# Graph attention layer: tanh(hW) transposed by DMA as fp16 halves, scores one slot later

**Trace summary.** The page is one execution under the profiler, slowest core; times in us unless marked ns, Lnnn a source line. Parts: engine busy times, 40 slices in busy tenths (PEclk is TensorE's granted clock), DMA queues, the critical chain, the costliest instruction groups (busy, mean ns, idle before and its releaser), DMA issues. The chain is left out here.

```text
span 495.9 us, 12719 instructions
## 1 busy us (share of the span) xinstructions
PE 476.1 (96%) x4010; PEld 373.7 (75%) x4010; DVE 394.4 (80%) x874; ACT 312.7 (63%) x904; POOL 378.9 (76%) x781
## 2 busy tenths in 40 slices
PE   4889999999999999999999999999999999999993
PEld 2557788778877887788778877887788788878762
DVE  6527888888898888888988888888888888986674
ACT  4566676667666666676676667766766676666420
POOL 4545778888888888898888888988888888885434
PEclk9789999999999999999999999999999999999998
DMA  5551404417172442617162350717144161312021
GB/s 166 116 102 34 99 18 96 104 26 157 33 165 34 121 63 52 133 31 166 34 160 23 82 117 19 166 33 161 27 106 87 34 150 34 97 34 81 3 79 49
DMA packets 78874, 40.81 MB, mean 82 GB/s; under 512 B 61655, under 2 KB 78808, under 8 KB 78808
## 3 DMA queue, kind: packets, MB, share of 16 engines
q1 hardware_dynamic: 77846, 39.99, 35.9%
q10 hardware_dynamic: 962, 0.01, 0.1%
HBM read 14.82 MB, written 12.58 MB: 55 GB/s over the span
## 5 line engine op out<-in xcount | busy, mean ns | idle before, releaser
L720 PEld LDWEIGHTS ps_o<-uhv,Ew 128*128 128x128 f32 x1536 | 234.4, 194 | 2.8 <-issue 2.1
L720 PE MATMUL ps_o<-uhv,Ew 128*128 128x33 f32 x1536 | 230.8, 235 | 0.7 <-DVE f L581 0.5
L565 DVE SCALAR_TENSOR_TENSOR Ew<-ps_X,adj_m 128x384 f32<-128x384 f32 x256 | 128.8, 543 | 1.9 <-PE ps_X L696 1.9
L416 ACT ACTIVATE th<-ps_hv 128x384 f32<-128x384 f32 x64 | 31.4, 490 | 96.3 <-PE ps_hv L791 96.3
L360 POOL TENSOR_TENSOR o_sb<-f,xh 128x384 f32<-128x384 f32 x64 | 63.8, 997 | 15.5 <-DVE f L598 15.5
L344 POOL TENSOR_TENSOR f<-f,h 128x384 f32<-128x384 f32 x64 | 64.0, 1001 | 9.4 <-ACT h L433 4.8
L763 PE MATMUL ps_hv<-W_hi,hT 128*128 128x384 f16 x192 | 63.0, 328 | 6.5 <-DMA hT<-h_half 6.5
L364 POOL TENSOR_TENSOR xh<-x_in,h 128x384 f32<-128x384 f32 x64 | 63.9, 999 | 3.3 <-ACT h L433 3.3
L669 DVE TENSOR_TENSOR h_half<-h,h_half 128x384 f16<-128x384 f32 x64 | 58.1, 907 | 10.3 <-ACT h_half L438 10.3
L747 PE MATMUL ps_g<-W_hi,hT 128*128 128x384 f16 x192 | 63.7, 332 | 0.0
L754 PE MATMUL ps_g<-W_lo,hT 128*128 128x384 f16 x192 | 63.6, 331 | 0.0
(11 more groups left out here) (98 smaller groups left out, 1030.3 us busy)
## 6 DMA issues: line engine op xcount, KB each, us to landing
x_in<-x SPq DMA_DIRECT2D x15, 768.0 KB, 6.4
out<-o_sb SPq DMA_DIRECT2D x15, 768.0 KB, 4.8
adj_in<-adjT SPq DMA_DIRECT2D x16, 64.0 KB, 7.3
hT<-h_half SPq DMA_TRANSPOSE x64, 2.8
out<-o_sb SPq DMA_DIRECT2D x4, 192.0 KB, 1.9
W_sb<-W SPq DMA_DIRECT2D x1, 576.0 KB, 4.0
x_in<-x SPq DMA_DIRECT2D x1, 576.0 KB, 5.4
W_sb<-HwT SPq DMA_DIRECT2D x1, 576.0 KB, 6.7
```

What stands on the lines that cost most here:

```text
L565: dve.scalar_tensor_tensor(out=Ew[:, u, :].rearrange("p (a i) -> p a i", a=UG), in0=ps_X[u % 2][:, 0:UG * P].rearrange("p (a i) -> p a i", ...
L720: last = pe.matmul(ps_o[:, cols], Ew[:, u, pos * P:(pos + 1) * P], uhv[:, k % RING, cols], start=True, stop=True)
```

**Timings so far.**

| | before |
|---|---|
| time, median of 3 (lowest to highest) | 496.9 us (496.89 to 497.81) |
| profiled execution: its time, its span | 498.02 us, 495.9 us |
| busy, share of the span: PE / PE weight loads | 96% / 75% |
| busy, share of the span: DVE / ACT / POOL | 80% / 63% / 76% |
| granted TensorE clock, mean | 0.986 |
| 16 DMA engines, the main queue's share | 35.9% |
| transpose DMA of h, issue to landing | 2.8 us, one per graph |
| first bias product of two successive slots (L821), start | 300.16 and 307.26 us |
| four bf16 transposes of tables (L775) and what follows, start | 302.57 and 302.89 us |

**Computes.**

```python
h = relu(layernorm(x))                                  # 64 x 128 x 384
hw = einsum('bnd,ade->bane', h, W);  th = tanh(hw)
attn = th @ w_src + swapaxes(th @ w_dst, 2, 3)
attn = where(attn >= 0, attn, 0.2 * attn)
attn = softmax(where(~adj, -999.0, attn), axis=-1)
f = elu(einsum('banm,bame->bane', attn, hw) + b)
gate = sigmoid(h @ H_w.T + H_b)
out = x + gate * f + (1 - gate) * h
```

**Patch.**

- tanh(hW) is made twice by ACT, once in f32 and once rounded to fp16; DVE subtracts the two to get the low half, and a second transpose DMA per graph brings both halves to `thT`. The transposes on TensorE and ACT's copy out of PSUM go.
- The scores are nine fp16 products instead of three f32 ones and are made in the next slot; the tables, the mask and the attention follow one slot later (LAG 5).
- The three bf16 parts of each bias sit in row groups of their own (rows 64 to 95 and 96 to 127), so that each bias product uses 32 rows, and stand right before the outer products of row groups 0 and 1.
- Two of the three statistics operations on GpSimd are made for a pair of graphs at once; scaling U (`ucol`) moves from GpSimd to ACT; the statistics run five graphs ahead; rings hold 12 graphs instead of 8, loads and stores have three slots of four graphs.
- The order within a slot changes on DVE, ACT and GpSimd.

```diff
-RING = 8
-LAG = 4
-AHEAD = 3
+RING = 12
+NR = RING // DG
+LAG = 5
+AHEAD = 5
+G_ROW = 64
+V_ROW = 96
 # SP
+            def transpose_th(n):
+                sp.wait_ge(th_lo_ready, n + 1)
+                need(sp, sd_made, n - 2)
+                sp.dma_start_transpose(thT[:, n % 3, :, :].rearrange("p t (c i) -> p (t c) i", c=KC),
+                                       th_half[:, n % 2, :, :].rearrange("p t d -> p (t d)")).then_inc(thT_here[n % 3], 16)
+            for k in range(-2, NB + 3):
+                if live(k + 2):
+                    transpose_h(k + 2)
+                if live(k):
+                    transpose_th(k)
...
 # POOL
-                    pool.tensor_scalar(uhv[:, rl, E:H * (E + 1):E + 1], ex[:, rl, U_], WS, 0.0, ALU.mult,
-                                       ALU.add).then_inc(ucol_ready, 1)
+                if k % GB == 0 and live(n4):
+                    pool.tensor_scalar(veps[:, g, :], mv[:, g, 1:2], EPS, None, ALU.add).then_inc(pool_step, 1)
+                    pool.tensor_tensor(rstd[:, g, :], veps[:, g, :], minus_half[:, :].rearrange("p (b o) -> p b o", o=1),
+                                       ALU.pow).then_inc(pool_step, 1)
+                    for i in range(r4, r4 + GB):
+                        pool.tensor_scalar(nbias[:, i, :], mv[:, i, 0:1], rstd[:, i, :], -1.0, ALU.mult,
+                                           ALU.mult).then_inc(norm_ready, 1)
...
 # ACT
-                    act.copy(thT[:, k % 2, :], ps_T[:, 0:D]).then_inc(thT_ready, 1)
+                    act.activation(th_half[:, p0, 0, :], ps_hv[p0][:, 0:D], ACT.Tanh, scale=1.0 / WS)\
+                        .then_inc(th_hi_ready, 1)
+                    act.mul(uhv[:, rl, E:H * (E + 1):E + 1], ex[:, rl, U_], WS).then_inc(ucol_ready, 1)
...
 # DVE
+                    dve.wait_ge(th_hi_ready, n + 1)
+                    dve.tensor_tensor(th_half[:, n % 2, 1, :], th[:, n % 2, :], th_half[:, n % 2, 0, :],
+                                      ALU.subtract).then_inc(th_lo_ready, 1)
...
 # PE
-                        last = pe.transpose(ps_T[:, c * P:(c + 1) * P], th[:, p0, c * P:(c + 1) * P], ident[:, :])
+                def score(c):
+                    cols = slice(c * P, (c + 1) * P)
+                    thi, tlo = thT[:, (k - 1) % 3, 0, cols], thT[:, (k - 1) % 3, 1, cols]
+                    pe.matmul(ps_m[:, 0:NK], thi, proj_half[:, 0, c, :], start=(c == 0), stop=False)
+                    pe.matmul(ps_m[:, 0:NK], thi, proj_half[:, 1, c, :], start=False, stop=False)
+                    pe.matmul(ps_m[:, 0:NK], tlo, proj_half[:, 0, c, :], start=False, stop=False)
...
                 for c in range(KC):
+                    if live(n - 1):
+                        score(c)
                     if live(m):
                         attend(km, 3 * UG + c)
...
-                    pe.matmul(g, ones_bf[:, :], bias_tab[:, 0, :], start=False, stop=True).then_inc(gate_made, 1)
-                    pe.matmul(hv, ones_bf[:, :], bias_tab[:, 1, :], start=False, stop=True,
+                    pe.matmul(g, ones_bf[G_ROW:G_ROW + 32, :], bias_tab[G_ROW:G_ROW + 32, :], start=False, stop=True)\
+                        .then_inc(gate_made, 1)
+                    pe.matmul(hv, ones_bf[V_ROW:V_ROW + 32, :], bias_tab[V_ROW:V_ROW + 32, :], start=False, stop=True,
                               skip_group_check=True).then_inc(hvb_made, 1)
                     first_outer(km + 1, 0)
                     first_outer(km + 1, 1)
-                    for c in range(KC):
-                        pe.matmul(ps_m[:, 0:NK], thT[:, p0, c * P:(c + 1) * P], proj[:, c, :], start=(c == 0),
-                                  stop=False)
```

More of the change, by code:

```diff
@@ L54 @@
 WS = 64.0
-DEG = -200.0
+DEG = -200.0 * WS
 def build(nc, x, adjT, W, b_heads, w_src, w_dst, HwT, H_b, out):
@@ L77, in build @@
         head_rows = sb("head_rows", [P, UG])
-        minus_half = sb("minus_half", [P, 1])
+        minus_half = sb("minus_half", [P, GB])
         minus_one = sb("minus_one", [P, 1])
@@ L82, in build @@
         proj = sb("proj", [P, KC, NK])
+        proj_half = sb("proj_half", [P, 2, KC, NK], F16)
         shifts = sb("shifts", [1, NK])
@@ L90, in build @@
         bias_part = sb("bias_part", [P, 3, BC], BF16)
-        bias_tab = sb("bias_tab", [P, 2, D], BF16)
+        bias_tab = sb("bias_tab", [P, D], BF16)
         dst_w = sb("dst_w", [P, KC])
@@ L111, in build @@
         th = sb("th", [P, 2, D])
-        thT = sb("thT", [P, 2, D])
+        th_half = sb("th_half", [P, 2, 2, D], F16)
+        thT = sb("thT", [P, 3, 2, D], F16)
         gate = sb("gate", [P, RING, D])
@@ L128, in build @@
         rT = sb("rT", [P, 2, UG, GB * P], BF16)
-        ps_T = bank("ps_T")
+        ps_t = bank("ps_t")
         ps_hv = [bank("ps_hv0"), bank("ps_hv1")]
@@ L137, in build @@
         blank = rT[:, 0, 0:2, :].rearrange("p a i -> p (a i)")[:, 0:D]
-        deg_ps = ps_m[:, P:P + GB * P]
+        deg_ps = ps_t[:, 0:GB * P]
         tab_ps = deg_ps.bitcast(BF16)
-        x_here = [sem("x_here0"), sem("x_here1")]
-        adj_here = [sem("adj_here0"), sem("adj_here1")]
+        x_here = [sem("x_here0"), sem("x_here1"), sem("x_here2")]
+        adj_here = [sem("adj_here0"), sem("adj_here1"), sem("adj_here2")]
         first_x_here = sem("first_x_here")
@@ L175, in build @@
         gate_ready = sem("gate_ready")
-        thT_made = sem("thT_made")
-        thT_ready = sem("thT_ready")
+        th_hi_ready = sem("th_hi_ready")
+        th_lo_ready = sem("th_lo_ready")
+        thT_here = [sem("thT_here0"), sem("thT_here1"), sem("thT_here2")]
         sd_made = sem("sd_made")
@@ L199, in build @@
         o_ready = sem("o_ready")
-        stored = [sem("stored0"), sem("stored1")]
+        stored = [sem("stored0"), sem("stored1"), sem("stored2")]
         last_stored = sem("last_stored")
@@ L243, in load @@
                 need(sp, xh_ready, n - RING)
-                need(sp, adj_cast, (q - 1) * (DG // GB))
+                need(sp, adj_cast, (q - NR + 1) * (DG // GB))
                 g = slice(par * DG, par * DG + DG)
@@ L252, in store @@
                 sp.dma_start(o_v[q], o_sb[:, g, :]).then_inc(stored[par], 16)
[L254 removed]
+            sp.dma_start(x_in[:, 0:GB, :], x_v[0][:, 0:GB, :]).then_inc(first_x_here, 16)
             sp.dma_start(W_sb[:, 0], W.rearrange("(c p) d -> p c d", p=P)).then_inc(W_here, 16)
[L256 removed]
+            sp.dma_start(x_in[:, GB:DG, :], x_v[0][:, GB:DG, :]).then_inc(x_here[0], 16)
             sp.dma_start(W_sb[:, 1], HwT.rearrange("(c p) d -> p c d", p=P)).then_inc(H_here, 16)
@@ L260, in _ @@
             sp.dma_start(shifts_tab[0:3, :], shifts_part[:, :, :]).then_inc(shifts_here, 16)
-            sp.wait_ge(bias_step, 5)
-            for j in range(3):
-                sp.dma_start(bias_tab[j:j + 1, :, :], bias_part[:, j, :]).then_inc(bias_tab_here, 16)
             def transpose_h(n):
@@ L269, in transpose_h @@
                                        h_half[:, n % 2, :, :].rearrange("p t d -> p (t d)")).then_inc(hT_here[n % 3], 16)
[L271 to L280, removed]
@@ L281, in _, with place_biases @@
-            store(NQ - 2, NQ % 2, (NQ - 1) * DG)
+            def place_biases():
+                sp.wait_ge(bias_step, 5)
+                for w in range(2):
+                    for j in range(3):
+                        row = G_ROW + 32 * w + j
+                        sp.dma_start(bias_tab[row:row + 1, :], bias_part[w * BR:w * BR + BR, j, :])\
+                            .then_inc(bias_tab_here, 16)
+            def transpose_th(n):
[3 more added lines that the diff above has]
+                                       th_half[:, n % 2, :, :].rearrange("p t d -> p (t d)")).then_inc(thT_here[n % 3], 16)
@@ new lines, in _ @@
+            load(1, 1, 2 * DG)
+            for k in range(-2, NB + 3):
[3 more added lines that the diff above has]
+                    transpose_th(k)
+                if k == -2:
+                    place_biases()
+                if k % DG == 3 and (k + 9) // DG < NQ:
+                    q = (k + 9) // DG
+                    load(q, q % NR, (q + 1) * DG)
+                if k % DG == 2 and k >= 10:
+                    q = (k - 10) // DG
+                    store(q, q % NR, (q + 1) * DG)
@@ L283, in _ @@
             for b in range(DG):
                 sp.wait_ge(o_ready, NB - DG + b + 1)
-                sp.dma_start(o_v[NQ - 1][:, b:b + 1, :], o_sb[:, RING - DG + b:RING - DG + b + 1, :])\
+                sp.dma_start(o_v[NQ - 1][:, b:b + 1, :], o_sb[:, (NB - DG + b) % RING:(NB - DG + b) % RING + 1, :])\
                     .then_inc(last_stored, 16)
-            for par in range(2):
-                sp.wait_ge(stored[par], 16 * ((NQ - par) // 2))
+            for par in range(NR):
+                sp.wait_ge(stored[par], 16 * len(range(par, NQ - 1, NR)))
@@ L319, in slot @@
                 n = k
-                n1, n2, n3 = n + 1, n + 2, n + 3
-                r2, r3 = (k + 2) % RING, (k + 3) % RING
```

(201 more changed lines are left out.)

53 lines of the change are left out of this document (2 added, 51 removed).

**Outcome.** The edit cost 18.7% of the run time.

The changed kernel takes 590.07 us (median of 4, 589.28 to 592.41) against 497.36 us before: a ratio of 1.187, 95% interval 1.183 to 1.191. The prediction of 479 us, with 498 us as its upper bound, was wrong.

The account below looks back on a forecast made before the run. DVE was to bound the slot at 6.75 us with small waits, against 7.10 us before: 64 x 0.35 us = 22 us less, some 4 us given back by lag and start, so 479 us, range 458 to 498.

Parts of the forecast that it names:

- GpSimd loses some 0.9 us of small operations per slot and ACT gains about 0.3 us; neither becomes the limit: GpSimd and ACT in each slot: 0.9 us less and 0.3 us more work, so neither engine was expected to limit the slot.
- small waits: In each mid-kernel slot: waits were allowed for only as small ones within a DVE-bound slot of 6.75 us.
- TensorE's saving: TensorE per slot: transposes 0.44, scores 0.16, bias and outer products 0.28, together 0.9 us less, so 6.2 us.
- DVE as the new limit: DVE per slot: one more subtraction adds 0.5 to 0.9 us to 6.1 us, so it needs 6.6 to 7.0 us.
- The rival that was named: DVE and GpSimd block each other in three long subtractions; slot 7.15 us, time 504 us; chance of slower 0.17.
- The start and the drain: At the kernel's ends: one more slot of lag and a longer start give back some 4 us.
- The second transpose DMA: Transpose DMA in each slot: its 2.8 us fit in the whole slot it has to land in.

**Why the prediction was wrong.**

**The main cause.** The changed kernel is slower because GpSimd's list was reordered: in every second slot the statistics of a pair of graphs stand ahead of the difference that DVE's gate needs, and they wait up to 6.9 us for DVE's aggregation. The difference then starts 3.4 to 4.1 us after its input is ready, against 0.4 us in those slots before the change. The gate, the division and the scaling of hW stand behind it, TensorE stands still for up to 1.87 us at the end of such a slot, and its clock falls again and again, to 0.835 over the run. With the difference put back ahead of the statistics, and nothing else changed, the kernel took 489.24 us instead of 590.07 us (497.41 us before the change).

**What the loss is made of.** From the first to the last start of the line that begins each slot on TensorE, a span of 63 slots: 444.6 us before the change (14.0 to 458.6), 427.3 us with the difference ahead of the statistics (16.1 to 443.4), 465.0 us with the late difference but with idle products in TensorE's pauses (15.3 to 480.3), 528.4 us in the changed kernel (15.3 to 543.7). So the rest of the change gains 17.3 us over these slots, and the late difference costs 37.7 us by waiting and 63.4 us by the clock. Seven idle products take about 1.1 us, more than the 0.87 us pause of every other slot, so some us of the 37.7 are likely theirs, and the clock's share, if anything, is larger. The changed kernel's own slots at full clock agree: 6.95 and 8.07 us for a pair, against 6.91 and 6.96 us with the difference ahead, so 1.15 us for a pair, some 36 us in 31 pairs (an estimate).

**"GpSimd loses some 0.9 us of small operations per slot and ACT gains about 0.3 us; neither becomes the limit": the step that failed.** The forecast judged GpSimd by busy time. That fell about as forecast, from 378.9 to 327.4 us, 0.8 us per slot. But the change also moved operations within GpSimd's list, and an engine that works in order passes a wait on to all that stands behind it. GpSimd was idle for 140.2 us in sum in front of the statistics, for about a third of that while the difference behind them was ready. The forecast allowed only for "small waits" in a slot of 6.75 us. The two kernels showed the new order, and the list of DVE showed that the aggregation comes after the ELU for which the difference waits; the two were not laid side by side.

**The clock was left out.** No term of the forecast allowed it to fall. Before, TensorE had no pause in the middle and the granted clock was 0.986; with pauses of up to 1.9 us it was 0.835 over the run. After one such pause it was 0.58 over the next 9.3 us, a stretch mostly at the lower of the two levels of 1.2 and 2.4 GHz; in the slot after another it stayed at 1.00. Taking work from TensorE opened the pauses: its work at full clock is 6.1 to 6.2 us in slots of 6.9 to 8.1 us. The Trainium skill, page "TensorE: Matmul & The Clock Gate", section "A second HAM failure mode: psum-queue depth-cycling", describes a kernel in which short, frequent pauses between groups of products make the clock swing between both levels. The trace agrees: pauses of 1.87 us in slots of about 8 us did it here.

**TensorE's saving: right.** Forecast 6.2 us per slot, measured 6.09 and 6.21 us busy in two slots at full clock, against 7.10 us before.

**DVE as the new limit: wrong.** The extra subtraction was forecast to bring DVE to 6.6 to 7.0 us per slot, which would then limit it. DVE was busy for 5.97 and 5.70 us in two slots of the changed kernel, and for 5.9 us per slot with the difference ahead of the statistics. Its busy time over the run hardly moved, from 394.4 to 401.3 us, and to 390.5 us with the difference ahead. The new subtraction takes 0.60 us, but the low half of h fell from 0.91 to 0.64 us and ELU from 0.83 to 0.61 us. Of the 64 subtractions for the low half, 32 took more than 0.7 us before, all of them beside GpSimd's 128 x 384 sum of x and h, and 10 in the changed kernel. That the new order makes such meetings rarer is read from the traces; no run tested it by itself. The rival that was named, DVE and GpSimd blocking each other, therefore did not happen either; the slower time came by another way.

**The start and the drain: too small.** Forecast 4 us. With the difference ahead of the statistics the first product comes 2.1 us later (16.1 against 14.0 us), and from the last start of that line to the end it takes 43.8 us against 37.3 us: 8.6 us in sum. That is half of the 17.3 us that the slots gain, and is why even then the kernel is only 8 us faster.

**What holds the slot at 6.9 us with the difference ahead of the statistics.** The forecast was 6.75 us with DVE as the limit. With the difference ahead of the statistics the time of 489.24 us is inside the forecast range, but slots of 6.91 and 6.96 us take turns, and no engine's busy time holds them. In the first it is a loop: TensorE's last attention product, then DVE's reciprocal, division and scaling, then TensorE's next products, with a pause of 0.71 us. In the second DVE's gate still waits for GpSimd's difference, for 0.90 us, which there stands behind the parts of the tables, and the pause is 0.88 us; over the run the gate waits 27.1 us for GpSimd, against 64.9 us in the changed kernel and 23.5 us before the change. Moving the scaling ahead of the gate as well gave 491.32 us, no gain: TensorE then waits for DVE's weighting, which follows the division too. How far the slot could still come down was not tried.

**The second transpose DMA: right.** It lands in 2.8 us, as the first does, and in the whole run TensorE's products waited 0.4 us for it and its weight loads 1.3 us.

**What to carry to other kernels.**

When a change reorders an engine's list, go through every operation that may now wait, and ask what stands behind it and who needs that: the share of busy time can fall while the engine becomes the one that holds all others up. When work is taken from a TensorE that had no pause, look at where its pauses will lie and how long they will be, because a long one costs the clock as well as itself; idle products in the pause tell the two prices roughly apart in one run.

**What the runs showed of the hardware that was not expected.**

- The granted clock went with the long pauses more than with their sum. With 47.6 us of waits for the scaling in 61 pauses, mostly 0.7 to 0.9 us, it was 0.984; with 66.8 us in 48 pauses of up to 1.9 us it was 0.835; with the scaling moved ahead of the gate alone, 30.4 us in 47 pauses of up to 1.2 us at another place of the slot and 6.3 us at its start, it was 0.904, although the sum was smaller than in the first case.
- Work that computes nothing made the kernel 64 us faster (590.07 to 526.02 us): the granted clock rose from 0.835 to 0.987, while DVE's gate waited no less for GpSimd (85.2 us in sum against 64.9 us).
- The same two DVE operations on the same data were 30% and 27% shorter (0.91 to 0.64 us, 0.83 to 0.61 us) in another order of DVE and GpSimd. Why is not shown by a run of its own.
